# Extra PE products at three places of the attention walks

## The chip, the cores and the metric

The kernel runs on one core of a Trainium2 chip. The metric is the device time of one execution in microseconds. The runs of the kernel before have a median of 8021.71 us (8016.29 to 8026.61, three runs).

## What is computed

Four graph layers in a row, each behind a layer norm and a ReLU, each added to the running node features: a degree-normed convolution, an attention layer with batch norms and a feed-forward block, a relational convolution in two steps, and an attention layer with a gate. There are 6250 nodes of 128 features and 100,000 edges. The change touches the edge part of the two attention layers, which in the reference is (here the last layer's, two heads; the second layer's has eight heads and an extra edge from each node to itself):

```python
q = (nodes @ Wq + bq).reshape(n, H, DH)
k = (nodes @ Wk + bk).reshape(n, H, DH)
v = (nodes @ Wv + bv).reshape(n, H, DH)
alpha = jnp.einsum('ehd,ehd->eh', q[dst], k[src]) / jnp.sqrt(jnp.float32(DH))
amax = jax.ops.segment_max(alpha, dst, num_segments=n)
ex = jnp.exp(alpha - amax[dst])
denom = jax.ops.segment_sum(ex, dst, num_segments=n)
w = ex / denom[dst]
msg = v[src] * w[:, :, None]
agg = jax.ops.segment_sum(msg, dst, num_segments=n).reshape(n, F)
```

The inputs are drawn with sorted `dst`; the features, weights and edges are random.

## The kernel before

The edges are sorted by target and cut into 832 tiles of 128 edges, none of which crosses a window of 128 target nodes (50 windows). `attention_edges` walks over the tiles once per attention layer: `l1te` in the trace is the walk of the second layer, `l3te` that of the fourth. A walk has 52 stages of 16 tiles, and each stage has four groups of four tiles. The main loop on PE and on DVE has 54 passes; pass s works on the scores of stage s, the softmax and weights of stage b = s - 1 and the last sums of the stage before that. What follows calls a pass in the steady state a turn.

The order on each engine is written out by hand; engines meet through semaphores that are waited for at the places the code names.

- **GpSimd** only gathers (line 1510): one indirect transfer per tile brings the 128 source rows (value and key, 1 KB each) into a ring of 48 tiles. From tile 48 on, ahead of each group of four it waits until DVE has weighed the group twelve groups back (`weighted`).
- **SP** loads, per stage, the tile-local target numbers (`local`), masks and ends.
- **DVE** makes the 0/1 selection matrices from `local` (`make_selt`, L1699), multiplies looked-up queries with gathered keys (`product`, L1708), reduces to scores (`reduce`, L1717), runs the scans that give the maximum per target (`scan_forward`, `scan_back`, `scan_carries` at L1745, `pick`, `join_ends`, `take_top`, `shift`), forms the factor for the running sums (`make_factor`, L1799), weighs the values (`weigh`, L1819) and adds the tile sums into the accumulator of the window (`add`, L1835).
- **ACT** copies the turned selection matrices from PSUM to SBUF (`move_sel`, L1644, four per stage), takes the exponentials (`exps`, L1650 to L1658, which also builds the small diagonal `diag`), and moves the turned weights (`take_weights`, L1666; `put_beside`).
- **PE** looks up queries by selection matrix (`look_up`, L1541: a register load, then twelve 16-bit products of 128 columns per group), turns the selection matrices (`turn_sel`, L1550, four transposes per group), turns the scores (L1559), sums the scan ends over heads (`summarise`, L1565), hands the carries back (`hand_back`, L1572 and L1573), spreads alpha (`spread_alpha`, L1588), turns the weights (`turn_weights`, L1578 and, with `first`, L1581) and forms the tile sums (`sum_up`, L1599). A float32 product shows as two instructions.

In one pass PE goes through: `summarise`; `turn_sel` of the first group; a look-up; the last two sums of the stage before; `hand_back`, which waits for `carried` from DVE's `scan_carries`; `turn_sel` of the second group, which waits for ACT's copy of the first; a look-up; `turn_sel` of the third and the fourth group; `spread_alpha`, which waits for ACT's `diag`; `turn_weights`; two look-ups; the first four sums, which wait for `weighted` and ACT's copies; `turn_scores`; ten more sums.

Two waits matter below. ACT's `move_sel` waits for PE's transposes and, from the fourth group on, for PE's sums of an earlier group; nothing else. DVE's `scan_carries` waits for PE's `summarise` (and for signals that are long there):

```python
dve.wait_ge(summarised, b + 1)
...
act.wait_ge(turned, n + 1)
if n >= V:
    act.wait_ge(summed, G * (n - V + 1))
```

Semaphores are given back and used again between the layers, so the trace can name an operation of an earlier layer as the releaser of a wait.

Of the kernel before, what the change touches and what calls it, by code (L numbers as in the profile page):

```python
# [5 lines left out]
P = 128  # L6
# [23 lines left out]
BF16 = mybir.dt.bfloat16  # L30
# [37 lines left out]
def windows_of(nc, g, engine, first, count=4, at=TA, top=NW - 1):  # L68

    _, values = nc.values_load_multi_w_load_instructions(  # L70
        g.rows[0:1, bass.ds(first + at, count)], engines=(engine,), min_val=0, max_val=top,
        skip_runtime_bounds_check_because="tile_tables clamps every entry to this range")
    return values
# [1373 lines left out]
def attention_edges(nc, g, sem, name, heads, qparts, first, acc, aw):  # L1447
# [9 lines left out]
    with Stage(nc, name) as st:  # L1457
# [26 lines left out]
        pb = st.ps("pb")  # L1484
        ps = [st.ps(f"ps{b}") for b in range(3)]
        pt = st.ps("pt", (P, G, P), BF16)
        px = pb[:, 2 * P:4 * P].rearrange("p (k s h) -> p k s h", k=2, h=HS)

        gathered = [sem(f"{name}_g{r}") for r in range(RG)]
# [10 lines left out]
        def slot(t):  # L1500
            return ps[t // 2 % 3][:, t % 2 * aw:(t % 2 + 1) * aw]

        with nc.Block() as block:
            @block.gpsimd
            def _(pool):
                for t in range(T):
                    n = t // G
                    if t >= R and t % G == 0:
                        pool.wait_ge(weighted, n - RG + 1)
                    pool.indirect_dma_start(rows[:, t % R, :], None, g.pair_d,  # L1510
                                            bass.IndirectOffsetOnAxis(g.src_i[:, t:t + 1], 0)).then_inc(gathered[n % RG], 16)
# [18 lines left out]
            @block.tensor  # L1530
            def _(pe):
                def look_up(n):
                    ws = windows_of(nc, g, mybir.EngineType.PE, n * G)
                    pe.wait_ge(selt_made, n // GS + 1)
                    if n >= 2:
                        pe.wait_ge(used, n - 1)
                    for i in range(G):
                        k = n % GS * G + i
                        lhs = selt[:, n // GS % 3, k, :]
                        for part in range(3):  # L1540
                            mm = nc.tensor.matmul(pq[n % 2][:, i * D:(i + 1) * D], lhs,  # L1541
                                                  qparts[:, part, bass.ds(ws[i] * D, D)],
                                                  start=(part == 0), stop=(part == 2))
                    mm.then_inc(looked, 1)

                def turn_sel(n):
                    if n >= 1:
                        pe.wait_ge(moved, n)
                    for i in range(G):
                        mm = nc.tensor.transpose(pt[:, i, :], selt[:, n // GS % 3, n % GS * G + i, :], g.identb[:, :])  # L1550
                    mm.then_inc(turned, 1)

                def turn_scores(b):
                    pe.wait_ge(reduced, GS * (b + 1))
                    if b >= 1:
                        pe.wait_ge(shifted, b)
                        pe.wait_ge(taken, b)
                        pe.wait_ge(factored, b)
                    nc.tensor.transpose(pb[:, 0:P], scores[:, b % 2, :], g.ident[:, :]).then_inc(scores_turned, 1)  # L1559

                def summarise(b):
                    pe.wait_ge(spread, b + 1)
                    if b >= 1:
                        pe.wait_ge(carried, 2 * b)
                    nc.tensor.matmul(pb[0:HS, P:P + 2 * S], g.by_head[:, :], spread_sb[:, :, :].rearrange("p k s -> p (k s)"),  # L1565
                                     start=True, stop=True).then_inc(summarised, 1)

                def hand_back(b):
                    pe.wait_ge(carried, 2 * b + 2)
                    if b >= 1:  # L1570
                        pe.wait_ge(picked, b)
                    nc.tensor.matmul(pb[:, 160:160 + S], g.of_head[:, :], over[:, b * S:(b + 1) * S], start=True, stop=True)  # L1572
                    nc.tensor.matmul(pb[:, 160 + S:160 + 2 * S], g.of_head[:, :], back[:, :],  # L1573
                                     start=True, stop=True).then_inc(handed, 1)

                def turn_weights(b):
                    pe.wait_ge(expd, b + 1)
                    mm = nc.tensor.transpose(px[:, 0, :, :].rearrange("p s h -> p (s h)"), ex[:, :], g.ident[:, :])  # L1578
                    if first:
                        pe.wait_ge(firsts, b + 1)  # L1580
                        mm = nc.tensor.transpose(px[:, 1, :, :].rearrange("p s h -> p (s h)"), mf[:, :], g.ident[:, :])  # L1581
                    mm.then_inc(ex_turned, 1)

                def spread_alpha(b):
                    pe.wait_ge(diagd, b + 1)
                    if b >= 1:
                        pe.wait_ge(factored, b)
                    nc.tensor.matmul(pb[:, 192:192 + 2 * HS], g.ones[0:HS, :], diag[:, :],  # L1588
                                     start=True, stop=True).then_inc(alpha_spread, 1)

                def sum_up(t):
                    n = t // G
                    if t % G == 0:
                        pe.wait_ge(weighted, n + 1)
                        pe.wait_ge(beside, n + 1)
                        pe.wait_ge(moved, n + 1)
                    if t >= 6 and t % 2 == 0:
                        pe.wait_ge(added, t - 4)
                    nc.tensor.matmul(slot(t), sel[:, n % V, t % G, :], ve[:, n % V, t % G, :],  # L1599
                                     start=True, stop=True).then_inc(summed, 1)  # L1600

                pe.wait_ge(set_up, 1)
                look_up(0)
                look_up(1)
                for s in range(NS + 2):
                    b = s - 1
                    here = 0 <= b < NS
                    if here:
                        summarise(b)
                        turn_sel(GS * b)  # L1610
                    if s < NS:
                        look_up(GS * s + 2)
                    if b >= 1:
                        sum_up(S * (b - 1) + 14)
                        sum_up(S * (b - 1) + 15)
                    if here:
                        hand_back(b)
                        turn_sel(GS * b + 1)
                    if s < NS:
                        look_up(GS * s + 3)  # L1620
                    if here:
                        turn_sel(GS * b + 2)
                        turn_sel(GS * b + 3)
                        spread_alpha(b)
                        turn_weights(b)
                    if s < NS - 1:
                        look_up(GS * s + 4)
                        look_up(GS * s + 5)
                    if here:
                        for k in range(4):  # L1630
                            sum_up(S * b + k)
                    if s < NS:
                        turn_scores(s)
                    if here:
                        for k in range(4, 14):
                            sum_up(S * b + k)
# [54 lines left out]
            def _(dve):  # L1691
# [132 lines left out]
                def add(t):  # L1824
# [9 lines left out]
                    part = acc[:, bass.ds(w * aw, aw)]  # L1834
                    nc.vector.tensor_tensor(part, part, slot(t), ALU.add).then_inc(added, 1)  # L1835

                nc.vector.memset(over[:, 0:1], FAR)
                nc.vector.memset(back[:, :], FAR)
                nc.vector.memset(scores[:, :, :], 0.0)
# [73 lines left out]
def attention(nc, g, sem, name, heads, weights, biases, transposed, scale, own, acc, aw):  # L1913

    with Stage(nc, name) as st:
        qparts = st.sb("qparts", [P, 3, NP], BF16)
        attention_nodes(nc, g, sem, name + "n", weights, biases, transposed, scale, heads, qparts, own)
        attention_edges(nc, g, sem, name + "e", heads, qparts, own is not None, acc, aw)
# [972 lines left out]
```

## Time and profile before

| | us |
|---|---|
| median of three runs | 8021.71 |
| profiled execution | 8013.78 |
| its span, first to last instruction | 8011.9 |
| first attention walk (L1541's first to last) | 1709.4 to 3346.4 |
| mean granted clock over the span | 0.658 of full speed |

The profile's page gives PE 59% busy, DVE 49%, GpSimd 51%, ACT 13%; no engine is full, and the walks, in which every engine waits in each turn, are read from the order in time. In a row of the order in time, the first number is the start in us from the span's start, the second the duration from the start of the first to the end of the last instruction of the row, `xN` the number of instructions merged into it, and the bracket at the end the idle time of the engine just before it with what ended that time. A granted clock of 0.50 is 1.2 GHz, 1.00 is 2.4 GHz.

### The profile page before, as it was taken

Reading aid. Unit: us, or ns where it says so; the run is one execution under the profiler, and the core shown is the slowest. Engines: PE = TensorE matmul, PEld = TensorE weight load, DVE = VectorE, ACT = ScalarE, POOL = GpSimd, SP = SyncE. Lnnn points to the kernel's source line nnn. Section 1 sums busy time; section 2 is a strip of 40 time slices with the busy share of each in tenths; the row PEclk is TensorE's granted clock in tenths of the full one; section 3 lists DMA queues with packets and bytes.
Section 4 is the critical chain, followed back from the end, with each engine's and each line's share of the span. In section 5 each row is a group of like instructions: output and inputs, shape, how many; then the busy total and the mean of one; then the engine's idle time right before and its main releaser. Section 6 shows DMA issues by size and latency. Waiting matters only on the chain. (4 is left out here: it accounts for less than half of the span.)

```text
span 8011.9 us, 102224 instructions
## 1 busy us (share of the span) xinstructions
PE 4738.5 (59%) x22088; PEld 3651.8 (46%) x22088; DVE 3915.5 (49%) x11580; ACT 1048.6 (13%) x3230; POOL 4112.3 (51%) x4231
## 2 busy tenths in 40 slices
PE   4677777745555555588666666344444355555556
PEld 4566666624444444444444444233333244444445
DVE  7444444544444444564555555344444344444445
ACT  4000000231111111143000000011111111111113
POOL 1566665344544554301666665666666555554542
PEclk9855555666666666698788788555555566665657
DMA  2433333232322222426444444122222433332223
GB/s 44 129 84 85 84 84 84 66 101 88 90 88 87 88 89 87 94 92 233 126 132 134 129 132 119 53 56 56 55 56 56 82 92 88 91 89 88 89 87 79
DMA packets 424231, 738.74 MB, mean 92 GB/s; under 512 B 98986, under 2 KB 278531, under 8 KB 417140
## 3 DMA queue, kind: packets, MB, share of 16 engines
q0 software_dynamic: 173824, 438.05, 20.7%
q1 hardware_dynamic: 241428, 289.29, 10.9%
q10 hardware_dynamic: 8592, 6.82, 0.3%
q8 instruction: 172, 2.82, 0.1%
q14 instruction: 215, 1.76, 0.1%
HBM read 614.99 MB, written 120.01 MB: 92 GB/s over the span
## 5 line engine op out<-in xcount | busy, mean ns | idle before, releaser
L1510 POOL DMA_INDIRECT xh<-pair_d,src_i x1664 | 1640.5, 986 | 1602.3 <-DVE l1te_ve L1819 564.2
L2269 POOL DMA_INDIRECT l2e_rows<-msg_d,msg_i x832 | 799.1, 960 | 786.5 <-POOLq L2500 345.5
L722 PE MATMUL l0e_ps<-l0e_rows,l0e_sel 128*128 128x256 f32 x1664 | 937.2, 665 | 322.6 <-DVE l0e_sel L742 267.3
L689 POOL DMA_INDIRECT l0e_rows<-node_d,src_i x832 | 785.7, 944 | 519.5 <-issue 217.5
L940 POOL DMA_INDIRECT l2f_rows<-msg_d,msg_i x832 | 787.6, 947 | 465.3 <-issue 218.6
L998 PE MATMUL l2f_ps<-l2f_rows,l2f_sel 128*128 128x128 f32 x1664 | 454.3, 436 | 731.3 <-DVE xh L1030 400.4
L2362 PE MATMUL l2e_ps<-l2e_rows,l2e_sel 128*128 128x256 f32 x1664 | 555.3, 486 | 382.9 <-DVE l2e_sel L2451 352.2
L998 PEld LDWEIGHTS l2f_ps<-l2f_rows,l2f_sel 128*128 128x128 f32 x1664 | 384.2, 321 | 828.9 <-issue 441.8
L756 DVE TENSOR_TENSOR early_acc<-early_acc,l0e_ps 128x264 f32 x832 | 357.1, 429 | 657.9 <-PE l0e_ps L724 268.9
L2362 PEld LDWEIGHTS l2e_ps<-l2e_rows,l2e_sel 128*128 128x128 f32 x1664 | 390.1, 245 | 540.6 <-DVE l2e_sel L2451 388.9
L724 PEld LDWEIGHTS l0e_ps<-l0e_of_rel,l0e_sel 128*128 128x128 f32 x1664 | 525.6, 316 | 135.3
L2418 DVE TENSOR_TENSOR l_acc<-l_acc,l2e_ps 128x256 f32 x832 | 349.7, 420 | 484.9 <-DMA l0e_rows<-node_d,src_i 292.3
L722 PEld LDWEIGHTS l0e_ps<-l0e_rows,l0e_sel 128*128 128x128 f32 x1664 | 422.6, 311 | 328.5 <-DVE early_acc L756 213.4
L1030 DVE TENSOR_TENSOR xh<-xh,l2f_ps 128x128 f32 x832 | 239.1, 287 | 429.8 <-PE l2f_ps L998 144.3
L1038 DVE TENSOR_SCALAR l2f_sel<-iota,dloc,coef 128x128 f32<-128x128 f32 x832 | 298.6, 360 | 254.2 <-issue 171.5
L1541 PE MATMUL l1te_pq<-l1t_qparts,l1te_selt 128*128 x2496 | 353.1, 285 | 109.7 <-issue 72.1
L1541 PE MATMUL l3te_pq<-l3t_qparts,l3te_selt 128*128 x2496 | 354.9, 285 | 88.4 <-issue 56.5
L1599 PE MATMUL l1te_ps<-l1te_ve,l1te_sel 128*128 128x144 f32 x1664 | 360.7, 368 | 60.9 <-DVE l1acc_acc L1835 45.4
L1599 PE MATMUL l3te_ps<-l3te_ve,l3te_sel 128*128 128x130 f32 x1664 | 346.0, 361 | 56.1 <-DVE l_acc L1835 43.3
L1541 PEld LDWEIGHTS l1te_pq<-l1t_qparts,l1te_selt 128*128 128x128 bf16 x2496 | 262.2, 113 | 200.8 <-issue 152.5
L1599 PEld LDWEIGHTS l1te_ps<-l1te_ve,l1te_sel 128*128 128x128 f32 x1664 | 305.0, 252 | 94.7 <-issue 48.6
L1835 DVE TENSOR_TENSOR l1acc_acc<-l1acc_acc,l1te_ps 128x144 f32 x832 | 246.3, 296 | 208.0 <-PE l1te_ps L1599 157.8
(433 smaller groups left out, 7796.0 us busy)
## 6 DMA issues: line engine op xcount, KB each, us to landing
l0e_rows<-in_edge_attr_dram SPq DMA_DIRECT2D x832, 64.0 KB
msg_d<-l2a_msg SPq DMA_DIRECT2D x50, 1024.0 KB
l1te_local<-local_d SPq DMA_DIRECT2D x52, 512.0 KB
xh<-pair_d,src_i POOLq DMA_INDIRECT x1664
l2e_local<-local_d SPq DMA_DIRECT2D x52, 512.0 KB
l3te_local<-local_d SPq DMA_DIRECT2D x52, 512.0 KB
msg_d<-l2e_msg SPq DMA_DIRECT2D x50, 512.0 KB
l0e_rows<-node_d,src_i POOLq DMA_INDIRECT x832
```

What stands on the lines that cost most here:

```text
L689: pool.indirect_dma_start(rows[:, t % R, 0:width], None, table, bass.IndirectOffsetOnAxis(index[:, t:t + 1], 0)).then_inc(gathered[t % R], 16)
L722: mm = nc.tensor.matmul(ps[b][s][:, 0:full], sel[:, b, s, :], rows[:, r, :], start=True, stop=True)
L724: mm = nc.tensor.matmul(ps[b][s][:, full:full + RELS], sel[:, b, s, :], of_rel[:, b, s, :], start=True, stop=True)
L756: nc.vector.tensor_tensor(part, part, ps[b][s][:, 0:acc_width], ALU.add).then_inc(added, 1)
L940: pool.indirect_dma_start(rows[:, t % R, :], None, table, bass.IndirectOffsetOnAxis(index[:, t:t + 1], 0)).then_inc(gathered[t % R], 16)
L998: nc.tensor.matmul(ps[r % B][:, 0:D], sel[:, r // G % 2, r % G, :], rows[:, r, :], start=True, stop=True).then_inc(summed, 1)
L1510: pool.indirect_dma_start(rows[:, t % R, :], None, g.pair_d, bass.IndirectOffsetOnAxis(g.src_i[:, t:t + 1], 0)).then_inc(gathered[n % RG], 16)
L1541: mm = nc.tensor.matmul(pq[n % 2][:, i * D:(i + 1) * D], lhs, qparts[:, part, bass.ds(ws[i] * D, D)], start=(part == 0), stop=(part == 2))
L1599: nc.tensor.matmul(slot(t), sel[:, n % V, t % G, :], ve[:, n % V, t % G, :], start=True, stop=True).then_inc(summed, 1)
L2269: pool.indirect_dma_start(rows[:, t % R, :], None, table, bass.IndirectOffsetOnAxis(index[:, t:t + 1], 0)).then_inc(gathered[t % R], 16)
L2362: nc.tensor.matmul(ps[t % B][:, 0:width], sel[:, t // G % 2, t % G, :], rows[:, t % R, :], start=True, stop=True).then_inc(summed, 1)
L2418: nc.vector.tensor_tensor(part, part, ps[t % B][:, 0:width], ALU.add).then_inc(added, 1)
```

## The change

A PSUM bank `idle_out` and an SBUF tile `idle_in` (128 x 512, 16-bit, set once per walk to 0.5 by DVE) are added. A new helper issues products of the 16-bit identity with `idle_in` into `idle_out`; nobody reads `idle_out`, and the helper neither waits for a semaphore nor signals one. PE calls it with a count of four at three places of each pass: ahead of `hand_back`, ahead of `spread_alpha`, and ahead of the first sums. That is twelve products of 512 columns per stage of sixteen tiles, 1248 over both walks.

```diff
+        idle_in, idle_out = st.sb("idle_in", [P, 512], BF16), st.ps("idle_out")
...
+                def keep_going(count):
+                    for _ in range(count):
+                        nc.tensor.matmul(idle_out[:, :], g.identb[:, :], idle_in[:, :], start=True, stop=True)
+
                 def sum_up(t):
...
                     if here:
+                        keep_going(4)
                         hand_back(b)
                         turn_sel(GS * b + 1)
...
                         turn_sel(GS * b + 2)
                         turn_sel(GS * b + 3)
+                        keep_going(4)
                         spread_alpha(b)
                         turn_weights(b)
...
                     if here:
+                        keep_going(4)
                         for k in range(4):
                             sum_up(S * b + k)
...
+                nc.vector.memset(idle_in[:, :], 0.5)
                 nc.vector.memset(over[:, 0:1], FAR)
```

The second place on PE, before: the end of a look-up, the transposes of the third and fourth group, then alpha and the weights (`pt` holds the turned selection matrices, `pb` the small results).

```order
L1541 ISA
L1541 MATMUL l1te_pq<-l1t_qparts,l1te_selt 128x128
L1550 MATMUL l1te_pt<-identb,l1te_selt 128x128 x8
L1588 MATMUL l1te_pb<-l1te_diag,ones 128x16
L1578 MATMUL l1te_pb<-ident,l1te_ex 128x128
L1581 MATMUL l1te_pb<-ident,l1te_mf 128x128
L70 TENSOR_LOAD rows
```

The same place on PE with the change (lines have moved by one to five):

```order
L1542 ISA
L1542 MATMUL l1te_pq<-l1t_qparts,l1te_selt 128x128
L1551 MATMUL l1te_pt<-identb,l1te_selt 128x128 x8
L1594 MATMUL l1te_idle_out<-l1te_idle_in,identb 128x512 x4
L1589 MATMUL l1te_pb<-l1te_diag,ones 128x16
L1579 MATMUL l1te_pb<-ident,l1te_ex 128x128
L1582 MATMUL l1te_pb<-ident,l1te_mf 128x128
L70 TENSOR_LOAD rows
```

Four products of 512 columns now stand between the last transposes and the product that spreads alpha.

The third place on PE, before: the end of the second look-up, the first four sums, the turned scores, ten more sums, and the next pass's summary (`ps` holds the tile sums).

```order
L1541 ISA
L1541 MATMUL l1te_pq<-l1t_qparts,l1te_selt 128x128
L1599 MATMUL l1te_ps<-l1te_ve,l1te_sel 128x144 x4
L1559 MATMUL l1te_pb<-ident,l1te_scores 128x128
L1599 MATMUL l1te_ps<-l1te_ve,l1te_sel 128x144 x10
L1565 MATMUL l1te_pb<-l1te_spread,by_head 8x32
```

The same place on PE with the change:

```order
L1542 MATMUL l1te_pq<-l1t_qparts,l1te_selt 128x128
L1594 MATMUL l1te_idle_out<-l1te_idle_in,identb 128x512 x4
L1604 MATMUL l1te_ps<-l1te_ve,l1te_sel 128x144 x4
L1560 MATMUL l1te_pb<-ident,l1te_scores 128x128
L1604 MATMUL l1te_ps<-l1te_ve,l1te_sel 128x144 x10
L1566 MATMUL l1te_pb<-l1te_spread,by_head 8x32
```

Here the four stand between the look-up and the first sum. No other instruction of PE changes its place; on DVE one memset is added at the start of each walk.

## Rows read from the trace of the kernel before

**Rows 1.** Busy time by stretch, PE: the two walks.

```profile
core 0: us, PE busy (x), PEclk, DMA share, GB/s
1709.40:3347.20 1637.80, 899.07 (x5465) 0.62 0.31 87
6270.00:7890.00 1620.00, 872.29 (x5387) 0.60 0.32 89
```

**Rows 2.** Who waited for whom, 1786 to 3299 us: total, times, longest.

```profile
ACT l1te_sel L1644 <- DMA l0e_rows<-in_edge_attr_dram: 1074.1, 57, 23.8
POOL xh L1510 <- DVE l1te_ve L1819: 552.5, 61, 20.7
```

**Rows 3.** Order in time, GpSimd (POOL): where bursts of gathers begin, and one end.

```profile
1850.00 1.44 POOL L1510 DMA_INDIRECT xh<-pair_d,src_i  x1 [11.68 <-DVE l1te_ve L1819]
...
1880.68 1.44 POOL L1510 DMA_INDIRECT xh<-pair_d,src_i  x1 [10.03 <-DVE l1te_ve L1819]
...
2507.17 1.44 POOL L1510 DMA_INDIRECT xh<-pair_d,src_i  x1 [11.71 <-DVE l1te_ve L1819]
...
2526.42 0.95 POOL L1510 DMA_INDIRECT xh<-pair_d,src_i  x1 [0.30 <-issue]
2538.98 1.44 POOL L1510 DMA_INDIRECT xh<-pair_d,src_i  x1 [11.61 <-DVE l1te_ve L1819]
...
3299.10 1.44 POOL L1510 DMA_INDIRECT xh<-pair_d,src_i  x1 [11.71 <-DVE l1te_ve L1819]
...
6349.85 1.46 POOL L1510 DMA_INDIRECT xh<-pair_d,src_i  x1 [20.57 <-DVE l3te_ve L1819]
...
7846.53 1.42 POOL L1510 DMA_INDIRECT xh<-pair_d,src_i  x1 [9.89 <-DVE l3te_ve L1819]
```

**Rows 4.** Order in time, the end of the turn that began at 2507.17.

```profile
2530.30 0.58 ACT L1644 CAST l1te_sel<-l1te_pt 128x512 f32<-128x512 bf16 x1 [23.66 <-DMA l0e_rows<-in_edge_attr_dram]
...
2530.94 0.61 PE L1550 MATMUL l1te_pt<-identb,l1te_selt 128*128 128x128 bf16 x4 [7.73 <-ACT l1te_sel L1644]
...
2534.33 0.61 PE L1550 MATMUL l1te_pt<-identb,l1te_selt 128*128 128x128 bf16 x4 [0.68 <-ACT l1te_sel L1644]
...
2536.10 0.60 PE L1588 MATMUL l1te_pb<-l1te_diag,ones 8*128 8x16 f32 x2 [1.16 <-ACT l1te_diag L1658]
...
2537.35 0.37 ACT L1666 COPY l1te_weights<-l1te_pb 128x256 f32<-128x256 f32 x1 [1.31 <-PE l1te_pb L1581]
...
2538.03 0.68 DVE L1819 TENSOR_TENSOR l1te_ve<-xh,l1te_weights 128x512 f32<-128x512 f32 x1
```

**Rows 5.** Order in time, the first half of the same turn.

```profile
2508.58 1.88 PE L1599 MATMUL l1te_ps<-l1te_ve,l1te_sel 128*128 128x144 f32 x8
...
2509.91 0.30 DVE L1835 TENSOR_TENSOR l1acc_acc<-l1acc_acc,l1te_ps 128x144 f32 x1 [2.12 <-PE l1te_ps L1599]
...
2517.18 0.28 PE L1565 MATMUL l1te_pb<-l1te_spread,by_head 128*8 128x32 f32 x2 [1.52 <-issue]
...
2521.81 0.24 DVE L1745 TENSOR_TENSOR_SCAN l1te_over<-l1te_ends,l1te_over,l1te_pb 8x16 f32<-8x16 f32 x1 [3.66 <-DMA l0e_rows<-in_edge_attr_dram]
```

**Rows 6.** Order in time, the turn that began at 1850.00.

```profile
1851.38 1.22 PE L1599 MATMUL l1te_ps<-l1te_ve,l1te_sel 128*128 128x144 f32 x8
...
1859.07 0.23 PE L1565 MATMUL l1te_pb<-l1te_spread,by_head 128*8 128x32 f32 x2 [1.52 <-DVE l1te_spread L1736]
...
1859.23 0.40 PE L1550 MATMUL l1te_pt<-identb,l1te_selt 128*128 128x128 bf16 x4
...
1859.96 0.23 DVE L1745 TENSOR_TENSOR_SCAN l1te_over<-l1te_ends,l1te_over,l1te_pb 8x16 f32<-8x16 f32 x1
...
1877.79 0.61 PE L1588 MATMUL l1te_pb<-l1te_diag,ones 8*128 8x16 f32 x2 [1.79 <-ACT l1te_diag L1658]
```

**Rows 7.** The tile `selt`: count, then ns of one (least/median/most), first and last start.

```profile
L1550 PE MATMUL l1te_pt<-identb,l1te_selt x832: 219/314/314, 1774.3 to 3363.7; 128*128 128x128 bf16 x167
```

**Rows 8.** Busy time by stretch, PE, with the granted clock (columns as in rows 1).

```profile
1851.40:1858.40 7.00, 4.60 (x29) 1.00 0.33 94
...
2508.40:2509.20 0.80, 0.80 (x5) 0.50 0.00 0
...
2530.80:2538.00 7.20, 5.22 (x37) 0.50 0.17 64
```

## The prediction, made before the changed kernel ran

> **What bounds the kernel now.** The change touches only the two attention walks, which take 1637.8 and 1620.0 us of the span, at a mean granted clock of 0.62 and 0.60 [rows 1]. I looked first at who waits for whom inside a walk, then at the order in time of single turns (a turn is one pass of the loop, sixteen tiles). GpSimd gathers in bursts: sixteen gathers, then one long wait for DVE, 552.5 us in 61 waits over the first walk [rows 2]. So a turn is measured from the start of one burst to the start of the next: 2507.17 to 2538.98, 31.81 us. The burst itself ends at 2526.42 + 0.95 = 2527.37, 20.20 us after it began, and the other 11.61 us are the wait [rows 3].
>
> Why does that wait last 11.6 us? ACT stands still for 23.66 us and starts its first copy at 2530.30, 2.93 us after the burst's end. Then a chain runs that has no slack: PE's transposes at 2530.94 and 2534.33, the product that spreads alpha at 2536.10, DVE's weighing at 2538.03, GpSimd at 2538.98 [rows 4]. What ACT waits for before 2530.30 is in the code only PE (the transposes and the sums); the releaser that the row names is an earlier user of the same semaphore. And PE had been there long before: it summarises at 2517.18, and even DVE's scan, which needs only that, starts at 2521.81, 4.35 us after it should [rows 5]. So from some point inside a burst PE's signals arrive late, for most turns until 2.9 us after the last gather. I call this the hold; why it exists the trace does not say. The loop that sets the period is therefore: burst (20.2), hold (2.9), chain (8.7), burst.
>
> There are two kinds of turn. In the **quick** one of 1850.00 the summary runs at 1859.07 and the scan follows at 1859.96, before the hold; part of the chain is then done early and the next burst starts at 1880.68, after 30.68 us [rows 3, 6]. In the first walk 16 of the 46 turns from 1850.00 to 3299.10 are quick (under 31.2 us, 30.76 on average) and 30 are slow (31.90); the mean is 1449.10/46 = 31.50. In the second, 18 of the 48 from 6349.85 to 7846.53 are quick (30.42), 30 slow (31.64), mean 31.18; their first and last rows stand in [rows 3]. Thirteen quick turns follow a slow one and have the summary within 9.5 us of the burst's start, 9.07 in the one shown; most slow turns have it at 9.6 to 10.2, 10.01 in the one of 2507.17. The early ones are those in which PE's first sums already run at full clock: eight instructions in 1.22 us at clock 1.00, against 1.88 us where the clock is still 0.50 [rows 5, 6, 8].
>
> **The change part by part.** Each turn gets twelve products of 512 columns, in three fours; 52 turns in each of two walks, 1248 in all. No row shows one. The nearest is four transposes, also 512 columns of 16-bit numbers: 0.61 us at low clock, 0.40 at high, of which the last one's own 0.314 or 0.219 is mostly not streaming [rows 4, 6, 7]. So 128 columns cost (0.61 - 0.314)/3 = 0.099 us or (0.40 - 0.219)/3 = 0.060, and a four costs 16 times that: 1.58 us at low clock, 0.97 at high.
>
> First place, before the carries go back (L1572). PE gets there early and waits for DVE's scan, which the hold delays. A four fits in that wait in slow turns; in quick ones it pushes the hand-back by up to 1.6 us, into time that the hold covers, since ACT and DVE cannot go on before it ends. I take zero; without that cover it would be 1.6 us a turn.
>
> Second place, before alpha is spread (L1588). This lies in the chain. The gap is 1.16 us in a slow turn and 1.79 in a quick one [rows 4, 6], and the clock there is 0.50 from 2530.80 to 2538.00 [rows 8]. The last group of transposes has streamed by 2534.33 + 4 x 0.099 = 2534.73; a four then ends at 2536.31, 0.21 us after the product now starts. If it begins only at the recorded end, 2534.94, it ends at 2536.52: 0.42. I take 0.3 us for a slow turn, 0 for a quick one. Nothing takes up a delay here: DVE's factor and GpSimd wait directly behind. At high clock the price would be 0, as 0.97 is less than 1.16.
>
> Third place, before the first sums (L1599). PE does not wait there: its look-up runs right into the sums, and DVE is the one that waits, 2.12 us, for them [rows 5]. So the whole four moves the first sum, by 0.97 us if the clock has risen by then and by 1.58 if not. The two earlier places make PE denser, so I expect the clock to rise earlier in most turns, and the sums then take 1.22 instead of 1.88 us or more. A turn that had an early rise anyway thus goes from a summary at 9.1 to 9.5 to one at 10.0 to 10.5; one with a late rise stays near 10 or moves to 11.5. For a slow turn this costs almost nothing: the burst covers it, as there are more than 10 us between 2517.18 and the end of the hold. But the condition for a quick turn, a summary within 9.5 us, is then hardly ever met. I take 5 quick turns a walk instead of 16 and 18: 11 x (31.90 - 30.76) + 13 x (31.64 - 30.42) = 12.5 + 15.9 = 28 us.
>
> The sum: second place 0.3 x (104 - 10) = 28 us, lost quick turns 28 us, and 5 us for turns that fall so late that their scan too waits for the end of the hold (0.1 us each for about half of them). The new memset on DVE stands once at each walk's start, beside the much larger one of the accumulator (128x7200 against 128x512): nothing. Together 61 us. The profiled execution took 8013.8 us, the median of the three runs is 8021.7; so 8075 for a profiled execution like this one, and **8083** for the median.
>
> At one place a rule of the Trainium skill speaks against this sum. The rows show a granted clock of 0.50 (1.2 GHz) in the chain and 1.00 (2.4 GHz) only after PE has been busy for some microseconds [rows 8]. The Trainium skill, "TensorE: Matmul & The Clock Gate", Part 1, says that the slow clock is the default and that activity releases it. By that rule filling PE's waits would speed up the chain; by the rows PE is still empty for most of the hold, because all three fours run before or after it: PE's idle time before 2530.94 is 7.73 us, of which a four at the first place takes at most 1.6 [rows 4].
>
> **The rivals.**
> *The clock holds through the chain* (faster). If PE entered the chain at full clock, each of three groups of transposes would take 0.40 instead of 0.61 and the three products from 2536.10 to ACT's copy at 2537.35 about a quarter less of their 1.25: 0.6 + 0.3 = 0.9 us a turn, second place free, 0.9 x 100 = 90 us, 7932. Against it: the empty hold. Chance 0.05.
> *More quick turns* (faster). If the earlier rise brings the summary ahead of the hold in two turns of three, as where eight sums take 1.22 us now, 30 turns are won at 1.2 us, 36 us, and the second place costs 0.3 x 35 = 10: about 7996. It decides at whether a four in the third place costs more than the rise wins; by the prices above it costs 0.97 and wins 0.7. Chance 0.12.
> *Nothing on the path* (no change). The four at the second place fits because weight loads overlap it, and quick turns depend on something else: 8022, give or take 16. Chance 0.13.
> *The third place is on the path too* (much slower). If the hold ends later when the summary comes later, a turn pays 1.58 and 0.42: 2.0 x 104 = 208 us, 8230. It would decide if the summary fell within 3 us of the hold's end. Against it: in the slow turn shown there are 13 us between them. Chance 0.08.
>
> **How the numbers follow.** The forecast has 0.62. A measurement of this kernel can tell about 0.2%, 16 us. Faster by more than that: the clock's 0.05 and most of the second rival, 0.15. Slower: the forecast and the last rival, 0.70. Same: 0.15. The range is from 7990, which takes in the second rival and no change, to 8140, which is the forecast with the second place at 0.42, every quick turn lost and the late turns at twice the price (44 + 40 + 10), and some more for a hold that reacts. It leaves out the first and the last rival and a little more.
>
> **What would show it.** Second place right: PE's wait before L1588 is gone and the alpha product starts later after ACT's diagonal, 0.2 to 0.4 us; the wait of GpSimd for DVE grows by as much in slow turns. Third place right: the first sum later by 1 us or more relative to the burst, at a clock of 1.00 in most turns; summaries at 10 us or later; quick turns rare. First place: no change in when ACT's copy starts after the burst. Wrong if the copy no longer starts 2.9 us after the last gather, if PE's transposes in the chain take 0.40, or if turns of 30.7 us become the rule.

## The result and the profile after

The changed kernel takes 8050.16 us, the kernel before 8024.70 in the same comparison (medians of 11 runs each): a ratio of 1.0031, 95% interval 1.0022 to 1.0040, so 25 us slower. The forecast was 61 us slower. The side is right and the time lies in the range; the size is less than half of it.

The profiled execution took 8051.61 us, 37.8 more than the one before. The walks by stretch (columns as in [rows 1]), then who waited for whom from 1789 to 3310 us, both of the changed kernel:

```profile
1710.40:3360.30 1649.90, 1016.98 (x5968) 0.69 0.31 87
6289.00:7933.00 1644.00, 1004.09 (x5918) 0.67 0.31 87
```

```profile
ACT l1te_sel L1652 <- DMA l0e_rows<-in_edge_attr_dram: 953.2, 57, 23.9
POOL xh L1511 <- DVE l1te_ve L1827: 560.3, 58, 22.9
...
ACT l1te_sel L1652 <- PE l1te_pt L1551: 161.0, 125, 24.5
...
ACT l1te_sel L1652 <- issue: 131.3, 10, 21.6
```

The walks are 12 and 24 us longer than in [rows 1], although the granted clock rose from 0.62 and 0.60 to 0.69 and 0.67. ACT's first row is 121 us less than in [rows 2], but this is no gain: ACT's other two rows, which are put down to PE and to issue, were 135.1 and 44.1 before, so 113 us have only changed their name. GpSimd's row has grown by 8 us. Which turns pay shows in the order in time. A slow turn, from 2580.75 to 2613.18 (GpSimd, then the chain, as in [rows 3, 4]):

```profile
2580.75 1.44 POOL L1511 DMA_INDIRECT xh<-pair_d,src_i  x1 [12.40 <-DVE l1te_ve L1827]
...
2600.00 0.95 POOL L1511 DMA_INDIRECT xh<-pair_d,src_i  x1 [0.30 <-issue]
2603.91 0.58 ACT L1652 CAST l1te_sel<-l1te_pt 128x512 f32<-128x512 bf16 x1 [23.70 <-DMA l0e_rows<-in_edge_attr_dram]
...
2604.55 0.61 PE L1551 MATMUL l1te_pt<-identb,l1te_selt 128*128 128x128 bf16 x4 [5.36 <-ACT l1te_sel L1652]
...
2608.04 0.61 PE L1551 MATMUL l1te_pt<-identb,l1te_selt 128*128 128x128 bf16 x4 [0.68 <-ACT l1te_sel L1652]
...
2608.45 1.91 PE L1594 MATMUL l1te_idle_out<-l1te_idle_in,identb 128*128 128x512 bf16 x4
...
2609.47 0.28 ACT L1666 ACTIVATE l1te_diag<-ident,l1te_alpha 8x8 f32<-8x8 f32 x1
...
2610.29 0.61 PE L1589 MATMUL l1te_pb<-l1te_diag,ones 8*128 8x16 f32 x2
...
2612.22 0.68 DVE L1827 TENSOR_TENSOR l1te_ve<-xh,l1te_weights 128x512 f32<-128x512 f32 x1
...
2613.18 1.43 POOL L1511 DMA_INDIRECT xh<-pair_d,src_i  x1 [12.23 <-DVE l1te_ve L1827]
```

The hold is as it was: ACT's copy starts 2.96 us after the last gather ends. The wait of 1.16 us ahead of alpha's product [rows 4] is gone, and the product starts 0.82 us after ACT's diagonal began; in the kernel before that is 0.34. The four took 1.91 us, not 1.58, and the chain from ACT's copy to GpSimd 9.27 instead of 8.68 [rows 3, 4].

What follows such a turn, and the turn after that one (`PEld` loads weights; of some fours the trace holds three products), with the clock in two stretches (columns as in [rows 1]):

```profile
2613.87 0.59 PEld L1594 LDWEIGHTS l1te_idle_out<-l1te_idle_in,identb 128*128 128x128 bf16 x4
...
2614.14 0.81 PE L1594 MATMUL l1te_idle_out<-l1te_idle_in,identb 128*128 128x512 bf16 x3
2614.79 1.14 PE L1604 MATMUL l1te_ps<-l1te_ve,l1te_sel 128*128 128x144 f32 x8
...
2622.40 0.22 PE L1566 MATMUL l1te_pb<-l1te_spread,by_head 128*8 128x32 f32 x2 [1.52 <-DVE l1te_spread L1744]
...
2623.29 0.23 DVE L1753 TENSOR_TENSOR_SCAN l1te_over<-l1te_ends,l1te_over,l1te_pb 8x16 f32<-8x16 f32 x1
...
2643.91 1.44 POOL L1511 DMA_INDIRECT xh<-pair_d,src_i  x1 [10.38 <-DVE l1te_ve L1827]
...
2645.99 1.40 PE L1594 MATMUL l1te_idle_out<-l1te_idle_in,identb 128*128 128x512 bf16 x3 [0.22 <-issue]
2647.22 1.14 PE L1604 MATMUL l1te_ps<-l1te_ve,l1te_sel 128*128 128x144 f32 x8
...
2654.83 0.23 PE L1566 MATMUL l1te_pb<-l1te_spread,by_head 128*8 128x32 f32 x2 [1.52 <-issue]
...
2667.02 0.24 DVE L1753 TENSOR_TENSOR_SCAN l1te_over<-l1te_ends,l1te_over,l1te_pb 8x16 f32<-8x16 f32 x1 [11.22 <-DMA l0e_rows<-in_edge_attr_dram]
...
2676.48 0.94 POOL L1511 DMA_INDIRECT xh<-pair_d,src_i  x1 [12.38 <-DVE l1te_ve L1827]
```

```profile
2613.30:2614.70 1.40, 1.35 (x10) 1.00 0.00 0
2644.00:2647.00 3.00, 2.73 (x15) 0.50 0.22 66
```

The turn of 2613.18 comes after a slow one. Its third four begins 0.69 us into the burst and already finds the clock at 1.00, so that it costs 0.92 us up to the first sum, which is at 1.61; the summary is at 9.22, the scan follows at once, and the turn takes 30.73 us: quick. The turn of 2643.91 comes after a quick one. Here the clock is 0.50 up to the sums, the first sum is at 3.31, the summary at 10.92, the scan waits 11.22 us for the end of the hold, and the turn takes 32.57.

Counted over 48 turns of each walk (from 1786.3 and 6349.9 us before, from 1789.0 and 6365.4 after; quick is under 31.2 us): quick turns went from 16 and 18 to 23 and 18, and their length stayed (30.76 and 30.42 before, 30.71 and 30.41 after). Slow turns went from 31.89 and 31.64 to 32.61 and 32.35. The mean turn rose by 0.18 and 0.44 us, 48 x 0.62 = 30 of the 37.8 us.

### The profile page after: what moved, and what is told of

Same layout as the page of the kernel before. It is cut to its first block and busy times, and to the rows that moved or that the text cites. A ratio compares the mean times of both kernels' runs of the same rounds, so it can differ in the third digit from the quotient of the medians.

```text
span 8049.7 us, 104518 instructions
## 1 busy us (share of the span) xinstructions
PE 4993.0 (62%) x23132; PEld 3675.4 (46%) x23336; DVE 3911.1 (49%) x11582; ACT 1052.5 (13%) x3230; POOL 4116.2 (51%) x4231
## 5 line engine op out<-in xcount | busy, mean ns | idle before, releaser
L1843 DVE TENSOR_TENSOR l_acc<-l_acc,l3te_ps 128x130 f32 x832 | 234.7, 282 | 304.1 <-PE l3te_ps L1604 187.8
L1604 PE MATMUL l1te_ps<-l1te_ve,l1te_sel 128*128 128x144 f32 x1664 | 310.6, 327 | 88.9 <-DVE l1acc_acc L1843 66.5
L1604 PE MATMUL l3te_ps<-l3te_ve,l3te_sel 128*128 128x130 f32 x1664 | 296.3, 318 | 97.0 <-DVE l_acc L1843 77.7
```

## The experiments

All share the kernel before as partner, measured at the same time, because its own median differed between occasions (8025, 8011, 7895, 7991, 8000 us). Ratios are to that partner. The diffs are against the changed kernel; `keep_going(0)` stands for a call left out.

**Theory A**, called **W** from the second occasion on (from the two traces): the second place costs a slow turn some 0.5 us, but as it makes the end of the chain dense, the clock rises before the next look-ups and sums, and the next turn becomes quick. The third place takes that away where the clock has not risen. **Theory B** is the prediction. **Rival C**: the third place makes the early rise. **Theory L**: the delay at the second place, not the clock, makes turns quick.

### One place at a time

```diff
-                        keep_going(4)
+                        keep_going(0)
                         hand_back(b)
...
                         keep_going(4)
                         spread_alpha(b)
...
-                        keep_going(4)
+                        keep_going(0)
                         for k in range(4):
```

Above is the second place alone; the others are made in the same way.

Second place alone: 

> The four ahead of alpha's product alone; the fours at the first and third place are left out. Theory A, from comparing the two traces: a four there takes 1.9 us and not 1.58, so a slow turn goes from 31.9 to 32.4 (0.5 us or more) and from 31.6 to 32.2 in the second walk; but the clock then rises already before the first sums of the turns that follow a slow one, so quick turns are as many as before or more, 16 to 28 a walk. Together some 50 slow turns by 0.55 = +28, up to ten more quick ones at 1.3 = -13: 8030 to 8050 against 8024 before. Theory B, the prediction: +0.3 us a slow turn and 16 and 18 quick turns as before, 8042. The two are told apart by the length of a slow turn and by the clock at the first sums, less by the time.

Third place alone: 

> The four ahead of the first sums alone; the first and second place are left out. Theory A: without the second place the clock has not risen before the four, which so costs 1.6 to 1.9 us; summaries come at 10.5 us or later, quick turns fall to under 8 a walk, slow ones stay at 31.9 and 31.6: 8040 to 8055. Theory B, the prediction: the same direction, 5 quick turns a walk, +28 us, 8052. Rival C: it is the third place that makes the early rise of the clock seen in the changed kernel; then quick turns are 18 to 25 a walk with slow ones still at 31.9, and the time is 8005 to 8020.

First place alone: 

> The four ahead of the hand-back alone. Theories A and B: nothing, 8016 to 8032, turns as before, and ACT's copy still 2.9 us after the last gather. Rival D: a denser PE ahead of the hold leaves a higher clock in the chain or shifts the scan's successors; then slow turns change by 0.2 us or more, 20 us in all, either way.

First and third: 

> The changed kernel without its second place. Theory A: like the third place alone, 8040 to 8055, few quick turns, slow ones at 31.9 and 31.6, so that the changed kernel's time is the same for another reason: there the second place costs 0.7 us a slow turn and keeps the quick turns. Theory B: 28 us of quick turns lost, 8052. Rival C: 8005 to 8020, since the second place is all of the loss and the third all of the gain.

| kernel | ratio, 95% interval | quick turns of 96 | slow turns, us | quick after a slow turn | quick after a quick one |
|---|---|---|---|---|---|
| before | 1 | 34 | 31.89, 31.64 | 18 of 61 | 16 of 33 |
| changed | 1.0031 (1.0022 to 1.0040) | 41 | 32.61, 32.35 | 34 of 54 | 7 of 40 |
| second place | 0.9978 (0.9969 to 0.9988) | 59 | 32.18, 32.12 | 33 of 36 | 26 of 58 |
| third place | 1.0028 (1.0016 to 1.0040) | 32 | 32.01, 31.72 | 23 of 63 | 8 of 31 |
| first place | 1.0010 (1.0001 to 1.0019) | 34 | 31.85, 31.55 | 17 of 60 | 16 of 34 |
| first and third | 1.0045 (1.0029 to 1.0061) | 36 | 32.40, 31.74 | 24 of 59 | 12 of 35 |

The second place alone makes the kernel faster: the place to which the forecast gave a loss of 28 us. A slow turn is longer there, as said, but 33 of 36 slow turns are followed by a quick one. In time, PE of the kernel with the second place alone, from a slow turn's chain into the next burst, which begins at 2038.15:

```profile
2033.85 1.49 PE L1594 MATMUL l1te_idle_out<-l1te_idle_in,identb 128*128 128x512 bf16 x3 [0.22 <-issue]
2035.27 0.60 PE L1589 MATMUL l1te_pb<-l1te_diag,ones 8*128 8x16 f32 x2
...
2036.28 0.98 PE L1542 MATMUL l1te_pq<-l1t_qparts,l1te_selt 128*128 x12
2037.47 1.67 PE L1542 MATMUL l1te_pq<-l1t_qparts,l1te_selt 128*128 x12 [0.21 <-issue]
2039.15 1.22 PE L1604 MATMUL l1te_ps<-l1te_ve,l1te_sel 128*128 128x144 f32 x8
...
2046.83 0.27 PE L1566 MATMUL l1te_pb<-l1te_spread,by_head 128*8 128x32 f32 x2 [1.52 <-issue]
```

The first look-up takes 0.98 us (1.49 in the kernel before at a clock of 0.50, shown below), the second 1.67, the eight sums 1.22, and the summary is at 8.68 us. Rival C falls with the third place alone, which is slower and has no more quick turns. But theories A and B fall there too, in one point: quick turns did not drop to under 8 a walk, 15 and 17 are left, although no summary came within 9.5 us (9.69 is the earliest, 71 of 96 came at 10.5 or later). The measured 0.28% is 22 us, of which the turns of its profile explain 8; that execution was among its quicker ones. First and third is 36 us over its partner, where theory A had 16 to 31, and again has not lost its quick turns. The first place cost 0.1%, at the edge of what was expected.

### Clock or delay

Two products at the second place alone: 

> Two products instead of four ahead of alpha's product; nothing at the other two places. Two at 0.43 to 0.48 us are under an us and fit into PE's wait of 1.16, so alpha is not later in a slow turn. Theory W (the gain of the second place is the earlier rise of the clock): the rise comes later than with four, quick turns 17 to 28 a walk, slow ones back at 31.9 and 31.6: 7980 to 8010 against 8011, at best the delay of four saved with its gain kept. Theory L (the gain comes from the delay itself, which shifts GpSimd's next burst against PE's sums): without a delay no gain, 16 and 18 quick turns, 8005 to 8016.

No product, ACT's diagonal later:

```diff
+        idle_act = st.sb("idle_act", [P, 512], F32)
...
+                    nc.scalar.copy(idle_act[:, :], idle_in[:, :])
                     act.wait_ge(alphad, b + 1)
```

> No product is added; ACT instead copies 128x512 numbers that nobody reads ahead of the small diagonal, so that alpha's product is about 0.5 us later, as with four products, while PE waits. Theory W: slow turns are 0.5 us longer, the clock at the first sums is as before (mostly 0.50), quick turns 10 to 20 a walk, but a quick turn may be longer too: 8030 to 8055. Theory L: as with the four products at the second place alone, about 30 quick turns a walk, 7985 to 8000.

The four behind the weights' products alone:

```diff
                         turn_weights(b)
+                        keep_going(4)
```

> The four moved from ahead of alpha's product to right behind the products that turn the weights, ahead of two look-ups; nothing at the other places. Theory W: the chain to GpSimd is not longer (slow turns 31.9 and 31.6), the clock rises about as early as with four ahead of alpha, but the look-ups are later by up to 1.9 us, less what the higher clock gives back: summaries of 9 to 10 us, 20 to 30 quick turns a walk, 7975 to 8010. If the look-ups' delay decides, as at the third place: summaries at 10.5 or later, 15 quick turns a walk, 8020 to 8040. Theory L: no gain, as the burst is not shifted, 8011 to 8035.

This occasion was the one with the partner at 7895 us. Two products: 1.0019 (1.0005 to 1.0033), 73 quick turns, the clock at the first sums 0.54 on average (0.55 in the kernel before), so two bring no rise. The later diagonal: 1.0114 (1.0096 to 1.0131), 40 quick turns. A delay alone has fewer quick turns than its neighbours and costs twice what I expected, 90 us instead of 19 to 44. So a chain that is later as a whole is no gain. Behind the weights: 1.0043 (1.0027 to 1.0059), 66 quick turns; the clock at the first sums is higher (0.80), but they come later, 2.4 us into the burst in the median of the first walk's quick turns, 1.8 with two products. The time fits the look-ups' delay: 25 us by the medians, 34 by the ratio, where I had 9 to 29; the quick turns do not, of which I had 30. The counts of this occasion cannot be held against the 34 quick turns of the kernel before, as the partner ran 115 us faster than on the occasion before.

Theory L does not fall with the later diagonal, because that holds up PE's look-ups as well: in turns that follow a slow one and start their first sums at a clock of 0.50, these begin 1.66 us into the burst, as in the kernel before (1.64). The four at the second place hold up the burst and not the sums. First the kernel before, with a burst at 7281.64, then the second place alone (the second of its three traces), with a burst at 7294.31; in both the clock is 0.50 until the eight sums are done:

```profile
7279.88 1.49 PE L1541 MATMUL l3te_pq<-l3t_qparts,l3te_selt 128*128 x12
7281.68 1.85 PE L1541 MATMUL l3te_pq<-l3t_qparts,l3te_selt 128*128 x12 [0.32 <-issue]
7283.49 1.95 PE L1599 MATMUL l3te_ps<-l3te_ve,l3te_sel 128*128 128x130 f32 x8
...
7291.50 0.23 PE L1565 MATMUL l3te_pb<-l3te_spread,by_head 128*8 128x32 f32 x2 [1.54 <-issue]
```

```profile
7292.54 3.07 PE L1542 MATMUL l3te_pq<-l3t_qparts,l3te_selt 128*128 x24
7295.56 2.07 PE L1604 MATMUL l3te_ps<-l3te_ve,l3te_sel 128*128 128x130 f32 x8
...
7303.57 0.23 PE L1566 MATMUL l3te_pb<-l3te_spread,by_head 128*8 128x32 f32 x2 [1.53 <-DVE l3te_spread L1742]
```

PE's pause ahead of the second look-up is gone, the sums begin 1.25 us into the burst instead of 1.85, the summary is at 9.26 instead of 9.86, and the turn takes 30.17 us instead of 31.46, without an early rise. Counted over the turns behind a slow one: in the three traces of the second place alone the clock was up at the burst's start, or rose within 3 us of it, in 86 of 102 turns, and 80 of these became quick; in two traces of the kernel before it did so in 27 of 119, and 23 became quick. Of the turns with a later rise 15 of 16 became quick with the second place, and 10 of 92 without it. So an early rise is nearly always enough (theory W), and sums that begin earlier in the burst are enough too (theory L, in this form). How many of the 86 would be quick without the rise is not known.

To part the clock from the delay without loss, the products were later put where PE waits in the chain, 0.68 us ahead of the last transposes and 1.16 ahead of alpha, against the second place alone:

```diff
                         turn_sel(GS * b + 2)
+                        keep_going(1)
                         turn_sel(GS * b + 3)
-                        keep_going(4)
+                        keep_going(3)
                         spread_alpha(b)
```

> One product ahead of the last transposes and three ahead of alpha's: 1.29 us in a wait of 1.16, so alpha is 0.1 to 0.15 us later in slow turns. Theory W: the same products as with four at the second place, the same clock, 56 to 64 quick turns, and slow turns of 32.0 and 31.7: 0.3 us less in some 36 slow turns, 8 to 14 us under the second place alone, 0.995 to 0.998 of the kernel before. If the delay were the cause: 40 quick turns or fewer, no gain.

With `keep_going(2)` in the last place: 

> One product in PE's wait of 0.68 us ahead of the last transposes and two in the wait of 1.16 ahead of alpha's product: 0.43 and 0.86 us, which fit, so alpha is not later (0.34 us behind ACT's diagonal). Theory W, if three are enough to bring the clock's rise ahead of the first sums of a turn after a slow one: 50 to 62 quick turns, slow ones at 31.9 and 31.6 instead of 32.2, so 15 to 20 us less than with four at the second place, 0.995 to 0.997 of the kernel before. If three do not raise it: as the kernel before or 0.2% slower, as with two. If the delay were the cause of the quick turns: no gain.

Four: 0.9961 (0.9947 to 0.9975), 62 quick turns, slow turns 31.69 and 31.49. Three: 0.9965 (0.9953 to 0.9977), 60, 31.71 and 31.53. Both are faster than the kernel before, by 31 and 28 us, and so than the changed one. Alpha is hardly later (0.34 us behind the diagonal with three, 0.37 in the slow turns with four), so the gain needs no delay. PE and then GpSimd of the kernel with four:

```profile
2031.21 0.61 PE L1551 MATMUL l1te_pt<-identb,l1te_selt 128*128 128x128 bf16 x4 [0.68 <-ACT l1te_sel L1651]
2031.61 1.05 PE L1594 MATMUL l1te_idle_out<-l1te_idle_in,identb 128*128 128x512 bf16 x3
2032.98 0.39 PE L1589 MATMUL l1te_pb<-l1te_diag,ones 8*128 8x16 f32 x2 [0.32 <-ACT l1te_diag L1665]
2033.30 0.33 PE L1579 MATMUL l1te_pb<-ident,l1te_ex 128*128 128x128 f32 x1
2033.47 0.27 PE L1582 MATMUL l1te_pb<-ident,l1te_mf 128*128 128x128 f32 x1
...
2035.40 1.44 POOL L1511 DMA_INDIRECT xh<-pair_d,src_i  x1 [10.99 <-DVE l1te_ve L1826]
```

Here is a gain that I had not asked for: the clock is up inside the chain, alpha's product takes 0.39 instead of 0.60 us, and from its start to GpSimd's gather it is 2.42 us against 2.88 [rows 3, 4]. Alpha's product took 0.39 in 36 of the 104 turns (34 with three products, none in the kernel before).

This is not quite the way that theory W has. At the first sums the clock has mostly fallen again: behind a slow turn it is 1.00 in 13 of 33 turns with four and in 6 of 35 with three, where the second place alone has 26 of 36. And the turns under 31.2 us are of two kinds here. PE's second transposes ran before 23 us, as in a quick turn, in 50 and 40 of them (30 in the kernel before); the other 12 and 20 are slow turns with a shorter chain. The turns without early transposes take 31.45 and 31.42 us on average instead of 31.72. So a part of the gain is the chain and a part more quick turns; what makes these quick was not parted further.

### The third place beside the second, and once more

Second place alone, as reference: 

> The four at the second place alone, as the reference of this call: 10 to 18 us under the kernel before (0.9977 to 0.9986), 56 to 64 of 96 turns quick, slow ones at 32.2 and 32.1.

Second and third place: 

> Fours at the second and the third place. Against the second place alone, Theory W: the four ahead of the first sums costs turns that follow a quick one, where the clock has not risen, 1.5 us of their first sums and so their chance to be quick: 40 to 48 quick turns instead of 60, 15 x 1.4 = 21 us, and 0.1 to 0.2 in each slow turn, 7 us; together 20 to 40 us more than the second place alone. Theory B, the prediction: 5 quick turns a walk. If the third place were free beside a high clock: within 8 us of the second place alone.

The reference: 0.9988 (0.9979 to 0.9997), 61 quick turns. With the third place: 1.0034 (1.0022 to 1.0047), 43, slow turns 32.52 and 32.02. The third place costs 0.46%, 37 us, beside the second. It does so where theory W has it: after a slow turn 34 of 52 stay quick, after a quick one only 8 of 42 (29 of 61 in the reference).

On an earlier occasion the kernel before was traced once more, beside the changed kernel and the second place.

> The kernel before once more, for its trace beside the others of this call: its median was 8025 and 8011 on two occasions and 7895 on a third. Theory W (quick turns make the time): where it runs at 7895, some 65 to 75 of the 96 turns are quick; where it runs at 8010 to 8025, 30 to 40. If instead all turns are shorter or another part of the kernel is, the quick turns do not explain the occasion, and the other kernels of that occasion cannot be compared with the first traces by turns. Against itself: ratio 1.000.

> The changed kernel once more. Theory W: where the unchanged kernel has 30 to 40 quick turns it is 20 to 30 us slower, as first measured (1.0031); where it has 65 to 75, the fours have less to win and the same price, so it is 40 to 70 us slower (1.005 to 1.009). Theory B, the prediction: 60 us (1.0076) on any occasion, slow turns of 32.2, 10 quick turns.

> The four at the second place alone, once more. Theory W: a four there costs a slow turn 0.5 us and makes the next turn quick; 18 us faster, as first measured (0.9978), where the unchanged kernel has 30 to 40 quick turns; within 15 us of it where it has 65 to 75. If the first gain was the occasion's, it is slower by 20 to 30 us (1.003) either way.

The kernel before against itself 1.0007 (0.9994 to 1.0019), 36 quick turns at 7993 us. The changed kernel 1.0044 (1.0030 to 1.0058), 47. The second place alone 0.9986 (0.9977 to 0.9996), 61. The first findings stand. What sets an occasion's time is only partly the quick turns: 34 and 36 of them went with profiled executions of 8014 and 7997 us.

### The price of products in the chain, and the hold

Eight at the second place alone: 

> Eight products instead of four at the second place, nothing at the others. It prices the products in the chain: the further four add 1.7 to 1.9 us to every slow turn, 34.0 in the first walk, and 1.0 to 1.9 to a quick one, whose wait of 1.79 us does not cover eight. Theory W: the clock is at 1.00 at nearly all first sums and most turns that follow a slow one are quick; with every turn longer by 1 to 1.9 us that is 100 to 180 us more than with four: 8090 to 8190 where the unchanged kernel is at 8010 to 8025. Theory B, by 1.58 us a four at low clock, beyond the 0.3 of the first four: 8150 to 8200, quick turns 16 and 18.

Forty-eight at the first place alone: 

> Forty-eight products at the first place instead of four, none at the other two, so that PE stays busy from about 12 us after a burst's start until about 22 and enters the chain at full clock. This is the rival by which the clock holds through the chain: transposes there at 0.40 instead of 0.61, the products about a quarter shorter, a turn of 31.0 where it was 31.9; the quick turns go, as the hand-back comes behind the products. Together 31.0 a turn instead of a mean of 31.35: 7970 to 8000. If the clock falls in spite of it, the products take 0.43 us each, 20 us in all, and end in the chain: turns of 36 us or more, 8400 and above. If they start later than I think, they end behind the hold and delay the chain by that much: 8050 to 8300.

Eight: 1.0063 (1.0050 to 1.0076), 50 us, less than either theory had (80 us at least). PE, from the chain of a turn that took 31.11 us; the next burst begins at 2105.36.

```profile
2100.38 2.63 PE L1594 MATMUL l1te_idle_out<-l1te_idle_in,identb 128*128 128x512 bf16 x7 [0.22 <-issue]
2102.94 0.39 PE L1589 MATMUL l1te_pb<-l1te_diag,ones 8*128 8x16 f32 x2
...
2106.83 1.22 PE L1604 MATMUL l1te_ps<-l1te_ve,l1te_sel 128*128 128x144 f32 x8
...
2114.86 0.23 PE L1566 MATMUL l1te_pb<-l1te_spread,by_head 128*8 128x32 f32 x2 [1.52 <-DVE l1te_spread L1742]
```

Alpha came 1.86 us behind the diagonal in most turns, but the clock was at 1.00 at all 96 first sums, 93 summaries came within 9.5 us, and in 89 turns PE's second transposes ran before 23 us, ahead of the hold's end, as in quick turns. By length (31.2 us) only 29 count as quick: the 89 are quick turns with 0.9 us put in (31.64 and 31.32 on average). By theory W that is right, by its price not.

Forty-eight: 1.1089 (1.1071 to 1.1107), turns of 38.5 us. PE of that kernel, a burst whose last gather starts at 2069.56:

```profile
2063.76 5.34 PE L1594 MATMUL l1te_idle_out<-l1te_idle_in,identb 128*128 128x512 bf16 x20
2070.80 0.38 PE L1594 MATMUL l1te_idle_out<-l1te_idle_in,identb 128*128 128x512 bf16 x1 [1.70 <-issue]
2072.20 0.51 PE L1594 MATMUL l1te_idle_out<-l1te_idle_in,identb 128*128 128x512 bf16 x1 [1.02 <-issue]
2072.91 7.15 PE L1594 MATMUL l1te_idle_out<-l1te_idle_in,identb 128*128 128x512 bf16 x26 [0.19 <-issue]
...
2080.53 0.40 PE L1551 MATMUL l1te_pt<-identb,l1te_selt 128*128 128x128 bf16 x4
...
2082.68 0.40 PE L1551 MATMUL l1te_pt<-identb,l1te_selt 128*128 128x128 bf16 x4 [0.68 <-ACT l1te_sel L1650]
```

All 48 products are there (20 + 1 + 1 + 26). They wait for no semaphore, and yet PE ran two of them between 2069.10 and 2072.91; the other 26 ran 2.4 us and more after the burst's end, into the chain. It is so in nearly every turn: PE's pauses among the 48 products add up to 4.0 and 4.3 us (medians of the two walks). Then the clock did hold: the transposes shown took 0.40. From 2080.53 to the next gather at 2087.27 it is 6.74 us, against 8.04 in [rows 3, 4]. The prediction's first rival is worth more than its 0.9 us a turn, but the products that the hold pushed into the chain cost far more.

## Why the prediction was right in its sign and wrong in its size

**The frame held.** The loop of burst, hold and chain, the two kinds of turn and the place of ACT's copy are in the trace after as before.

**Second place: the step that failed.** Its price was too low, 0.48 us for a slow turn (0.34 to 0.82) where I took 0.3, since a product takes 0.43 to 0.48 us at low clock, not 0.395. The larger miss is the sign. I gave the second place a cost only, 28 us, and looked for the clock's gain in the chain alone. Its gain lies in the turn behind: there the clock rises earlier and the first sums come earlier in the burst, so that 95 of 102 turns behind a slow one were quick (33 of 119 in two traces of the kernel before). Alone it measured 0.9978, 0.9986 and 0.9988, a gain of 10 to 18 us. At this place I had weighed the Trainium skill's "TensorE: Matmul & The Clock Gate", Part 1, by which activity releases the slow clock, and set it aside because PE is empty in the hold. That is true for the chain's start, not for its end: with the products spread, alpha's product ran at 0.39 us.

**Lost quick turns: the mechanism failed, the sum only partly.** I forecast 10 quick turns; 41 and 47 were measured. First, a summary within 9.5 us is enough but not needed: before, all 13 such turns were quick, but also 18 of 31 with a summary at 10.0 to 10.5, and only 2 of 44 at 9.5 to 10.0; after, 7 of 19 at 10.5 to 11. So the summary's time alone does not decide. Second, the four ahead of the sums costs 0.92 us where the clock is already up (the turn of 2613.18), and the look-ups ahead of it are shorter by then. The second rival turned on whether it costs more than the rise wins; it does after quick turns (7 of 40 quick) and not after slow turns (34 of 54). The price of the third place, 28 + 5 us in the forecast, measured 22 alone and 37 beside the second.

**First place.** Nothing was forecast; 1.0010 is 8 us. What it delays was not tracked down.

By single runs: second -10 to -18, third +37, first +8, together 27 to 35 us, against 25 and 35 measured for the change. With the third place at the 22 it cost alone, the sum would be 12 to 20. The forecast had +28, +33 and 0. Its sign came out right because the third place costs more than the second place gains, a gain that the forecast did not have; in so far it was luck.

## What to carry to other kernels

Here the price and the gain of filler work lay at different places: the price where it stood, the gain behind it, at the end of the chain and in the next turn. So look at the stretch behind, up to the next turn, for the clock and for what comes earlier or later against what. Filler in waits was best: four products spread over two waits gained 0.39%, the same four in one place 0.12 to 0.22%, twelve in three places lost 0.31 and 0.44%. It is no rule: on the occasion with the partner at 7895 us two products in one wait lost 0.19%, and neither the four at the second place nor the spread ones were run there. A threshold read from one sample of turns ("quick if within 9.5 us") needs both directions counted before a forecast rests on it.

## What was not expected of the hardware

In the hold PE's own work stands still, not only its signals: in the burst that ends at 2070.50, products that wait for nothing stood still for all but 0.89 of 3.81 us and flowed again 2.4 us after its end. Whether PE was stopped or had not got its instructions was not told apart, and why it happens during gathers stays open; no run was made on it. And a delay of half a microsecond in the chain, without any work on PE, cost 90 us in 104 turns. Its turns are only 0.2 to 0.3 us longer than those of the same kind in the kernel before, some 30 us; the rest fits quick turns that were lost (40 against the neighbours' 73 and 66), but its partner was not traced.
